# A transformer block on one core: prologue reordered, gates kept as rows, first tile's scores from two products, low parts last

### Which function is being tuned?

```python
mod = (_silu(L0_c) @ L0_wmod).reshape(L0_c.shape[0], 6, 1, -1)
sa, ca, ga, sb, cb, gb = (mod[:, 0], mod[:, 1], mod[:, 2], mod[:, 3], mod[:, 4], mod[:, 5])
ga = (2 * (ga >= 0) - 1) * jnp.maximum(jnp.abs(ga), 0.25)
gb = (2 * (gb >= 0) - 1) * jnp.maximum(jnp.abs(gb), 0.25)
h = _layernorm(x, axis=-1) * (1 + ca) + sa
x = x + ga * attention(h, wq, wk, wv, wo)        # rotary q and k, causal softmax
h = _layernorm(x, axis=-1) * (1 + cb) + sb
x = x + gb * ffn(h, w12, b12, w3, b3)            # silu(x1) * x2 between the two products
return x
```

### Which lines change?

In the prologue the first key projection goes by `first_k`, which takes the products of the high part of `h` as soon as it is there and those of the low part one chunk later; ACT makes two of the four high parts. Nine matmuls whose result nobody reads (`hold`) stand before it. The turns of the second batch's `x`, the modulation row 3 and the lo parts of the second batch are put at other places among the projections and rotations. The gates are made from the modulation rows as they stand in PSUM, with three operations each in the slots 2 and 3, in place of being turned and made by five operations each after the first group, and go out as one transfer each. For the tile 0 of every unit the first product has `k_hi` and `k_lo` side by side as one moving operand, so that two matmuls stand where three were; DVE adds the second part to the mask in an operation of its own, four more in each such slot. `attend` takes the products of the high parts of a chunk before those of the low part, and `project_out` in the first slot of a unit takes all products of the low output weights last. The first output weights are loaded and split a slot sooner.

```diff
+        k_both = [sb(f"k_both{b}", [P, 2, T], f32r) for b in range(B)]
...
+                kT[s][b] = k_both[b][:, s, :]
...
+            def first_k():
+
+                for k in range(KC + 1):
+                    if k < KC:
+                        pe.wait_ge(*((h_hi[0], k + 1) if k < 2 else (h_hi_act, k - 1)))
+                        for a in range(2):
+                            pe.matmul(x_bank[:, :], wk_s[a][:, k, :], hT[0][:, k, 0:T], start=(k == 0 and a == 0), stop=False)
+                    if k >= 1:
+                        pe.wait_ge(h_lo[0], k)
+                        last = pe.matmul(x_bank[:, :], wk_s[0][:, k - 1, :], hT[1][:, k - 1, 0:T], start=False, stop=(k == KC))
+                last.then_inc(k_proj, 1)
...
+                    if i == 0:
+
+                        pe.matmul(s_banks[t][:, 0:2 * P].rearrange("p (a n) -> p a n", a=2)[:, :, 0:n], qT[0][b][:, t, :, :],
+                                  k_both[b][:, :, 0:n], start=True, stop=False)
+                        pe.matmul(s_banks[t][:, 0:n], qT[1][b][:, t, :, :], kT[0][b][:, 0:n],
+                                  start=False, stop=True).then_inc(scores_ready, 1)
...
+                for n, (lo, hi) in enumerate(CHUNKS[i]):
+                    done = chunks_to(s + SLOTS) - 2 * CHUNKS_UNIT + n + 1
+                    for bb, ready in enumerate((pT_hi, pT_lo)):
+                        need(pe, ready, 2 * CHUNKS_UNIT, g, done)
...
+                todo = [(h, a, bb) for h in range(REP) for a, bb in PARTS]
+                if s % TT == 0:
+                    todo.sort(key=lambda p: p[2])
+                for n, (h, a, bb) in enumerate(todo):
                     if s % TT == 0:
-
-                        pe.wait_ge(*((wo_lo, wo_lo_dve)[h // 2], 2 * LOAD[(SLOTS * g + s) // TT] + h % 2 + 1))
...
+                        load = LOAD[(SLOTS * g + s) // TT]
+                        if (a, bb) == (0, 0):
+                            pe.wait_ge(wo_hi, REP * load + h + 1)
+                        if bb == 1:
+
+                            pe.wait_ge(*((wo_lo, wo_lo_dve)[h // 2], 2 * load + h % 2 + 1))
...
+            def hold(count):
+
+                for _ in range(count):
+                    pe.matmul(x_bank[:, :], wk_s[0][:, 0, :], wk_s[0][:, :, :], start=True, stop=True)
...
-            warm(1)
+            pe.wait_ge(wk_hi, 1)
+            hold(2)
             turn_rows(1)
+            hold(7)
 
             pe.wait_ge(wk_lo, 1)
-            project_k(0, h_lo[0])
+            first_k()
             pe.wait_ge(wq_lo, 1)
             project_q(q_bank[:, :], 0, 0)
+            pe.wait_ge(x_normed[1], TT)
+            turn_x(1, range(KC))
             pe.wait_ge(wq_lo, 2)
             project_q(out_bank[:, :], 0, 1)
-            pe.wait_ge(x_normed[1], TT)
-            turn_x(1, range(KC))
-            pe.wait_ge(roped, 1)
-            modulation_rows(3)
             pe.wait_ge(roped, 2)
...
-            pe.wait_ge(mod_ready, 2)
-            turn_rows(3)
             pe.wait_ge(wv_lo, 1)
+            pe.wait_ge(roped, 1)
             project_v(0)
+            pe.wait_ge(roped, 4)
+            modulation_rows(3)
             pe.wait_ge(h_ready[1], KC)
...
+                if tile_of(s) == 0:
+
+                    for t in range(QT):
+                        need(dve, scores_ready, QT * SLOTS, g, QT * s + t + 1)
+                        n = width(s, t)
+                        nc.vector.tensor_tensor(
+                            prob_rows(s, t), s_banks[t][:, P:P + n].rearrange("p (j s) -> p j s", s=W32),
+                            mask_sb[:, T - n:T].rearrange("p (j s) -> p j s", s=W32), ALU.add).then_inc(scores_masked, 1)
...
-            for n in range(ROPE_FIRST - 1):
-                first_rotation(n)
-            for k in range(KC):
-                h_low(k)
+            dve.wait_ge(tables_in, 32)
+            first_rotation(0)
+            first_rotation(1)
+            h_low(0)
+            first_rotation(2)
+            h_low(1)
+            h_low(2)
+            first_rotation(3)
+            h_low(3)
+            first_rotation(4)
...
-            def gates():
...
+            def gate_rows(m):
+
+                dve.wait_ge(mod_rows, MODS.index(m) + 1)
+                if m == 2:
+                    dve.wait_ge(mod_made, 4)
+                row, x = mod_row[m], mod_banks[m][0:B, :]
+                link(nc.vector.tensor_scalar(row, x, 0.0, 0.5, ALU.is_ge, ALU.subtract))
+                link(nc.vector.scalar_tensor_tensor(out=x, in0=row, scalar=4.0, in1=x, op0=ALU.mult, op1=ALU.mult))
+                nc.vector.scalar_tensor_tensor(out=row, in0=x, scalar=0.5, in1=row, op0=ALU.max,
+                                               op1=ALU.mult).then_inc(gates_made, 1)
...
             group(0, first=True)
-            gates()
-            group(1)
...
+            for k in range(2, KC):
+                act.wait_ge(h_ready[0], k + 1)
+                split_hi(hT[0][:, k, 0:T], h_tmp[0][k], h_hi_act)
```

More of the change, by code:

```diff
@@ L354, in _ @@
             load_wmod_halves(0)
-            load_wmod_halves(1)
+            load_wmod(1, slice(0, KC // 2), wmod_half_in[1])
             sp.dma_start(acc[:, TT:2 * TT, :], x_tiles[:, TT:2 * TT, :]).then_inc(x_in[2], 16)
+            load_wmod(1, slice(KC // 2, KC))
             load_wk(0)
@@ L426, in group @@
                             load_wv(UNITS[v][0])
-                    if s == 2 and first:
-                        sp.wait_ge(mod_made, 5)
-                        load_wo(0)
                     if r == 3 and fresh(m // TT):
@@ L455, in group @@
                         blocks_to_keys(g, s - 1)
+                    if s == 1 and first:
+                        sp.wait_ge(mod_rows, 4)
+                        load_wo(0)
                     if s > 0 and makes_v(g, s - 1):
@@ L473, in group @@
                         store_v(g, 2 + s // TT)
[L474 to L479, removed]
+                    if first and s in (3, 4):
+                        a = 4 - s
+                        sp.wait_ge(gates_made, s - 2)
+                        sp.dma_start(gates_dram[a, :, :], mod_row[(2, 5)[a]]).then_inc(gates_out, 16)
             store_v(0, 1)
@@ L527, in slot_query @@
                 v, h = (SLOTS * g + s + 5) // TT, (s + 5) % TT
-                need(pe, roped, ROPE_GROUP, g, ROPE_FIRST + rope_q_at(s) - (1 if s % TT == 1 else 0))
+                if isinstance(g, int) and g == 0 and s == 0:
+                    pe.wait_ge(mod_ready, 2)
+                    turn_rows(3)
+                else:
+                    need(pe, roped, ROPE_GROUP, g, ROPE_FIRST + rope_q_at(s) - (1 if s % TT == 1 else 0))
                 pe.wait_ge(wq_lo, REP * LOAD[v] + h + 1)
@@ L538, in scores @@
                     n = width(s, t)
-                    product(s_banks[t][:, 0:n], lambda a, _: qT[a][b][:, QT * i + t, :, :],
-                            lambda a, _: kT[a][b][:, 0:n], [0]).then_inc(scores_ready, 1)
+                    if i == 0:
[3 more added lines that the diff above has]
+                                  start=False, stop=True).then_inc(scores_ready, 1)
+                    else:
+                        product(s_banks[t][:, 0:n], lambda a, _: qT[a][b][:, QT * i + t, :, :],
+                                lambda a, _: kT[a][b][:, 0:n], [0]).then_inc(scores_ready, 1)
             def attend(g, s):
@@ L547, in attend @@
                     need(pe, v_lo, 2, g, (s + SLOTS) // TT - 1)
[L548 to L555, removed]
+                for n, (lo, hi) in enumerate(CHUNKS[i]):
+                    done = chunks_to(s + SLOTS) - 2 * CHUNKS_UNIT + n + 1
+                    for bb, ready in enumerate((pT_hi, pT_lo)):
+                        need(pe, ready, 2 * CHUNKS_UNIT, g, done)
+                        for st_ in range(lo, hi):
+                            for a in range(2 - bb):
+                                last = pe.matmul(o_bank[:, :], v_s[a][:, b, st_, :], pT[bb][par][:, :, PLACES[par] - 1 - i + st_, :],
+                                                 start=(st_ == 0 and a == 0 and bb == 0), stop=(st_ == i and bb == 1))
                 last.then_inc(attn_done, 1)
@@ L561, in project_out @@
                 dst = dst or out_bank
+                if isinstance(g, int) and g == 0 and s == 0:
+                    pe.wait_ge(gates_made, 2)
                 need(pe, wo_added, SLOTS, g, s if added is None else added)
-                for h in range(REP):
+                todo = [(h, a, bb) for h in range(REP) for a, bb in PARTS]
+                if s % TT == 0:
+                    todo.sort(key=lambda p: p[2])
+                for n, (h, a, bb) in enumerate(todo):
                     if s % TT == 0:
-                        pe.wait_ge(*((wo_lo, wo_lo_dve)[h // 2], 2 * LOAD[(SLOTS * g + s) // TT] + h % 2 + 1))
-                    for a, bb in PARTS:
-                        last = pe.matmul(dst[:, :], attn[a][:, s % 2, h * P:(h + 1) * P], wo_s[bb][:, h, :],
```

(76 more changed lines are left out.)

37 lines of the change are left out of this document (16 added, 21 removed).

### Where does the old version spend its time?

One profiled execution on the slowest core, in us unless ns is written; L12 is line 12 of the kernel. 1 busy time (PEld: TensorE's weight loads), 2 busy tenths in 40 slices (PEclk: granted clock), 3 DMA queues, 4 the chain that ended last, 5 costly groups with the idle time before them and its releaser, 6 DMA issues.

```text
span 821.7 us, 11551 instructions
## 1 busy us (share of the span) xinstructions
PE 782.8 (95%) x3600; PEld 634.3 (77%) x3600; DVE 595.5 (72%) x1238; ACT 507.6 (62%) x1201; POOL 567.1 (69%) x384
## 2 busy tenths in 40 slices
PE   7879989988999999999999999999999999979997
PEld 2555768877888888888888888888888877757885
DVE  6566567867777868776877777787778688558785
ACT  2624666557667866776667656776767665864341
POOL 1634595767867786778677867797858898447453
PEclk9889999999999999999999999999999999998999
DMA  9611936677667756775587657867667856988011
GB/s 314 214 50 40 273 87 181 130 187 217 151 185 200 233 139 180 193 240 149 181 195 241 145 189 191 256 160 227 150 221 179 267 149 177 268 252 228 19 52 51
DMA packets 191885, 147.14 MB, mean 179 GB/s; under 512 B 62672, under 2 KB 168272, under 8 KB 189776
## 3 DMA queue, kind: packets, MB, share of 16 engines
q1 hardware_dynamic: 191408, 146.33, 63.5%
q10 hardware_dynamic: 416, 0.07, 0.0%
HBM read 91.82 MB, written 54.53 MB: 178 GB/s over the span
## 4 chain that ended last, share of the span: by engine, by line
PE 64%; POOL 12%; ACT 7%; DVE 7%; DMA 5%; SPq 2%; issue 2%; DVEq 0%; POOLq 0%; ACTq 0%
PE q_bank L510 15%; PE out_bank L568 14%; PE s_bank L510 9%; PE o_bank L554 8%; PE x_bank L510 7%; POOL pT_lo L1372 4%; ACT probs L1142 2%; POOL rope_tmp L1398 2%; PE s_bank L756 2%; DMA spread_dram<-turned 2%; POOL wo_lo_sb L1372 2%; ACT probs L1150 2%; DMA acc<-in_L_attn_x_dram 1%; POOL qT L1372 1%; PE s_bank L769 1%
## 5 line engine op out<-in xcount | busy, mean ns | idle before, releaser
L1372 POOL TENSOR_TENSOR pT_lo<-pT_raw,pT_hi 128x1024 fp32r<-128x1024 f32 (+1 forms) x96 | 194.3, 2038 | 65.3 <-ACT pT_hi L1119 65.3
L1142 ACT ACTIVATE probs<-probs,neg_max 128x32 f32<-128x32 f32 (+15 forms) x256 | 130.6, 512 | 151.2 <-DVE neg_max L819 151.1
L1372 POOL TENSOR_TENSOR qT<-rope_tmp,qT 128x512 fp32r<-128x512 f32 x64 | 83.1, 1299 | 93.1 <-ACT qT L1119 93.1
L510 PE MATMUL s_bank<-kT,qT 128*128 128x32 f32 (+15 forms) x768 | 124.5, 311 | 6.3 <-POOL qT L1372 4.2
L510 PEld LDWEIGHTS s_bank<-kT,qT 128*128 128x128 f32 x768 | 114.8, 192 | 16.5 <-issue 4.9
L838 DVE STREAM_TRANSPOSE turned<-probs 128x512 f32<-128x512 f32 (+1 forms) x64 | 96.7, 1511 | 41.7 <-DMA spread_dram<-turned 35.5
L1398 POOL TENSOR_TENSOR rope_tmp<-rope_tmp 128x512 f32<-128x512 f32 x80 | 110.3, 1386 | 23.3 <-DVE rope_tmp L796 23.3
L1150 ACT ACTIVATE probs<-probs,row_inv 128x32 f32<-128x32 f32 (+15 forms) x256 | 111.9, 508 | 1.2 <-DVE row_inv L828 1.2
L819 DVE CUSTOM_DVE_ANT_0 probs<-s_bank,mask_sb 128x32 f32<-128x32 f32 (+15 forms) x256 | 98.5, 433 | 17.7 <-PE s_bank L510 17.3
L568 PE MATMUL out_bank<-wo_hi_sb,attn_hi 128*128 128x512 f32 x248 | 98.9, 399 | 12.3 <-POOL wo_lo_sb L1372 8.0
L510 PE MATMUL q_bank<-hT_hi,wq_hi_sb 128*128 128x512 f32 x244 | 97.4, 399 | 2.4 <-DVE rope_tmp L796 2.3
(11 more groups left out here) (252 smaller groups left out, 1612.9 us busy)
## 6 DMA issues: line engine op xcount, KB each, us to landing
spread_dram<-turned SPq DMA_DIRECT2D x64, 256.0 KB, 3.8
pT_raw<-spread_dram SPq DMA_DIRECT2D x16, 1024.0 KB, 5.9
spread_dram<-turned SPq DMA_DIRECT2D x64, 192.0 KB, 4.2
pT_raw<-spread_dram SPq DMA_DIRECT2D x16, 768.0 KB, 4.9
wq_raw<-in_L_attn_wq_dram SPq DMA_DIRECT2D x36, 256.0 KB, 4.3
wo_raw<-in_L_attn_wo_dram SPq DMA_DIRECT2D x9, 1024.0 KB, 6.0
spread_dram<-turned SPq DMA_DIRECT2D x64, 128.0 KB, 4.1
pT_raw<-spread_dram SPq DMA_DIRECT2D x16, 512.0 KB, 6.3
```

The lines of the kernel that those rows point to most:

```text
L510: last = pe.matmul(dst, lhs(a, cc), rhs(b, cc), start=(k == 0), stop=(k == len(todo) - 1))
L1142: nc.scalar.activation(rows, rows, ACT.Exp, bias=neg_max[:, par, t:t + 1], scale=-1.0, accum_out=row_sum[:, par, t:t + 1]).then_inc(exp_do ...
L1372: nc.gpsimd.tensor_tensor(dst, src, hi.bitcast(f32), ALU.subtract).then_inc(done, 1)
```

### How fast was the old version?

| what | value |
|---|---|
| time, median of three | 820.6 us (818.54 to 821.0) |
| the profiled execution, its own time | 823.52 us |
| span of its profile | 821.7 us |
| PE busy in the span | 782.8 us (95%) |
| DVE, ACT, POOL busy | 595.5, 507.6, 567.1 us (72%, 62%, 69%) |
| PE busy from 0 to 20 us, 20 to 40, 40 to 50, 50 to 60 | 15.91, 17.05, 7.55, 7.25 us |
| PE busy from 200 to 400 us, 400 to 600 | 197.99, 199.26 us |
| DVE and POOL busy from 200 to 400 us | 151.17, 152.39 us |
| mean granted clock of PE in the span | 0.979 |
| granted clock from 20 to 40 us, 50 to 60, 200 to 600 | 0.83, 0.66, 1.00 |

### What did the forecast say?

A chain over all engines bounds the kernel until first scores at 51.17 us, later TensorE. Prologue 4.5, low output weights 5, gates 2.5 and tile 0 scores 5.5 sum to 17.5 us: 820.6 gives 803, shaded to 804 us, range 797 to 812.

### Did it help?

Change in run time: -2.6%.

The changed kernel takes 799.25 us (median of four, 796.39 to 801.83) against 820.8 us: a ratio of 0.9742, 95% interval 0.9704 to 0.978, so 21.5 us less. The forecast was 804 us, in a range of 797 to 812 us. The two profiled executions lie 24.9 us apart (823.52 and 798.66 us), since that of the kernel before was above its median.

The account below looks back on a forecast made before the run.

Parts of the forecast that it names:

- The prologue, 4.5 us: Before the first scores: earlier high parts, held clock and modulation row 3 behind the values bring first scores to some 46.5 us.
- The low output weights, 5 us: Output projection: with products of the low weights last, 5 us of 8.0 us of TensorE's waits are saved.
- The gates, 2.5 us: Where gate operations stood, TensorE waits 3.4 us for VectorE's copy; moving them into slots with room saves 2.5 us.
- The scores of tile 0, 5.5 us: Tile 0 slots: four matmuls fewer save 0.43 us in each of 16 units; 5.5 of 6.9 us taken.
- TensorE is the limit, so work taken from it counts in full: After the first scores: TensorE is busy 197.99 us of the 200 from 200 to 400 us, so savings count fully.
- The other side, masks that lengthen VectorE's chain: Tile 0 slots: four added masks cost about 1 us in all 16 units; about 823 us, chance of slower 0.03.

### Why was the prediction right, and where its terms were wrong?

The kernel got faster by 21.5 us (820.8 to 799.25 us, ratio 0.9742, interval 0.9704 to 0.978), and the forecast of 804 us held with its range of 797 to 812 us. The direction and the total were right; the terms were not, and their errors cancelled, so that the total came so close is in part luck. The main cause is at four places near the start, where TensorE stood still or ran at half clock: of the 24.2 us between the two profiles at the start of the last scores, 3.4 us are won before the first scores, 6.9 in the first slot, 4.3 in the slot of the first output weights, and 7.0 over the slots 12 and 13, behind the transfers of the gates. The other slots give 2.7 us.

**The prologue, 4.5 us: right.** The prediction saw first scores at some 46.5 us. They start at 47.80 us in the profile of the changed kernel, 3.4 us earlier than the 51.17 us before, and at 46.69 to 47.03 us, 4.1 to 4.5 us earlier, in four variants that leave the prologue alone. What differs is the clock. From the end of the first keys to the first scores all of them take 21.3 us, the kernel before 23.3 us. The first keys end at 27.9 us before, at 26.5 us in the changed kernel, where the granted clock was 0.79 from 21 to 24 us in spite of the nine matmuls that nobody reads, and at 25.4 to 25.7 us in the four variants, where it was 1.00. With the nine matmuls left out the clock was 0.62 there and the keys ended at 26.5 us; that kernel took 797.39 us, ratio 0.9733, which is not to be told from the changed kernel's. So the held clock is worth about 1 us at the first scores, when it holds, and it held in four profiles of five. The other 3.4 us are left to the earlier high parts, to modulation row 3 behind the values and to the other moves in the prologue; none of these was tried alone.

**What the prediction left out: the first slot, 6.9 us.** It stopped at the first scores and did not price what follows them. There the kernel before took 16.60 us at a granted clock of 0.71, the changed one 9.73 us at 1.00, though in two variants with the same work in this slot 11.3 us at 0.85, so that of the 6.9 us 5.3 to 6.9 are to be counted on. One cause is a wait that was wider than needed: the query projection waited for the sixth rotation, which reads another bank. With that wait put back alone the stretch took 15.61 us, TensorE stood 3.35 us and the projection ran at half clock after it; the kernel took 800.99 us, ratio 0.9775 (0.9757 to 0.9794), 2.7 us more by the ratios, 5.0 us in the timeline. The other goes with the clock after the idle time ahead of the first scores: with thirteen fillers in that time the kernel before did the slot in 14.32 us, 2.3 us less. The two overlap: each was followed by a lowered clock in this same slot.

**The low output weights, 5 us: the waits went, but the order of the products brought little.** The prediction took most of these waits as time saved by putting the products of the low weights last. The table of waits gave 8.0 us, and the changed kernel waits 0.8 us. But with the products in the old order again, and 5.6 us of these waits back, the kernel took 799.86 us, ratio 0.9747, 0.4 us more. The step that failed is the one from a wait's length to the time: in the steady groups these waits stand ahead of a slot that GpSimd limits, and what TensorE saves it waits there, for a rotation (5.0 us in seven times in the changed kernel, 0.4 us with the old order). In one such unit the old order made one slot 1.34 us longer and the slot two later 1.14 us shorter. What was won at these weights, 4.3 us in the one slot where the first of them are used, is there with the old order too (12.50 and 12.51 us against 16.79 us). In that slot the kernel before stood 2.02 and 0.67 us for them and ran at a lowered clock after, and the changed kernel, which loads and splits these weights a slot sooner, does not stand. That the sooner loading did it is argued from this; it was not tried alone. The term came out near its size by another way than the one it was priced for.

**The gates, 2.5 us: the place was right, the cause and the size were wrong.** The prediction saw the single wait of 3.4 us for VectorE's copy and blamed the gate operations on VectorE. The two slots concerned gained 7.0 us, and the cause is the form in which the gates left, four transfers of 512 single values each. With four such transfers added to the changed kernel, and no operation of VectorE, it took 805.72 us, ratio 0.9819 (0.9793 to 0.9844), 6.3 us more: the four stores behind them took 11.60 us to issue in place of 1.98, VectorE's transpose waited 9.55 us and TensorE 4.51 us. In the page of the profile the packets under 512 B fell from 62,672 to 60,564, 2,108 fewer, close to the 4 x 512 = 2,048 single values. Four such transfers added to the changed kernel brought 2,112 back. The Trainium skill, DMA: Bandwidth & Descriptors, Rules for kernel authors, says that a non-contiguous last dimension becomes one descriptor per element; the packet count agrees.

**The scores of tile 0, 5.5 us: 1.6 us by the ratios, 2.6 us in the timeline.** The price of 0.43 us a slot was right: in a steady slot eight matmuls took 0.85 us where twelve took 1.29. With three products again the kernel took 801.27 us, ratio 0.9762 (0.9739 to 0.9785), and its timeline from slot 2 to slot 64 was 2.6 us longer, not 6.5. "TensorE is the limit, so work taken from it counts in full" failed in the second unit of the groups. There GpSimd was busy 11.83 of 11.83 us and 9.32 of 9.32 us in two slots of one such unit, and TensorE, with 0.43 us less to do, waited 0.89 us for a rotation in place of 0.45. TensorE's 99% hid that: a wait of 0.89 us in a unit of 41.9 us hardly shows in a share. The Trainium skill, Perfetto Trace Analysis, Optimization Strategy, says that a kernel can have regimes in which the most-contended engine changes; the two stretches agree, with GpSimd at 100% there and at 71% over the span.

**The other side, masks that lengthen VectorE's chain: did not come.** The four mask operations take 0.67 us a slot (10.7 us in 16 slots), where about 1 us was feared, and TensorE's wait for VectorE's maxima is 1.9 us in all, as before (2.0). Beside the waits for rotations the wait on VectorE that grew most is the one for the attention's low part (4.0 us against 0.7); it is 4.1 us without the masks too. Taking the masks away together with the two products did not make the kernel faster: it took 801.27 us against 799.25.

### What carries over to other kernels?

Before pricing work taken from the busiest engine, look at the busy time slot by slot: where a second engine is at 100%, even for two slots in eight, the saving comes back as a wait. A wait for a copy or a rotation is followed back through the queue: a few transfers of single values can hold up all that is issued behind them, and the engine that shows the wait is three steps away. Near the start of this kernel a wait of TensorE often cost a second time, in the clock after it, so a wait for more than the bank that is written is worth removing. Whether the clock fell differed between profiles of the same code, so what a change does to the clock is not read from one profile each.

### What did the runs show of the hardware?

The granted clock after an idle time is not the same from run to run. Ahead of the first scores TensorE stood 2.36 us in the changed kernel, 2.37 us with the old order of the output projection's products, 2.38 us with three products for the scores of tile 0, 2.38 us with the wide transfers added and 2.44 us without the nine matmuls that nobody reads. After it the clock of the first slot was 1.00, 1.00, 0.74, 0.85 and 0.85, and with three products the matmuls of the projection right after the scores ran 0.43 us apart in place of 0.23. Its first slot (start and end, length, busy time of PE, PEld, DVE, ACT and POOL, granted clock, share and GB/s of the DMA engines):

```profile
46.69:59.99 13.30, 13.30 (x52) 10.71 (x53) 6.03 (x16) 4.06 (x14) 2.94 (x3) 0.74 0.28 81
```

Such a slot is 1.6 us longer at the same work, and 3.6 us longer with four matmuls more. The changed kernel's own times spread from 796.39 to 801.83 us; that the clock is the reason was not shown.

The first key products show the same. TensorE stood 0.92 to 1.15 us ahead of them in the four variants in which the clock stayed at 1.00, and 1.25 us in the changed kernel, where it fell 1.3 us later, with the same matmuls ahead of the idle time.

A matmul of the scores of tile 0 takes on average 0.107 us from start to start, over widths of 32 to 128 columns before and 32 to 256 after, with its weights loaded anew each time. The columns are 960 in all in either form, twelve matmuls or eight, so at the same columns the time of a slot's scores followed the number of matmuls. That holds for the sum: in the first slot of the changed kernel the single starts lie 0.06 to 0.19 us apart.
